# Output centring folded into the value weights and first states, and td1 on 32-column tiles

## The diff under test

- The piece cen goes, with its matrix `center` and its 16 matmuls. In its place fold2 takes the mean over j off the permuted Wv once, and the piece first takes it off the first state, for each group.
- first moves from ACT to DVE: a reduction over j, a wait of DVE for it, and one multiply-add that writes kv.
- gsq and gn read bonus in SBUF in place of a bank; bonus has a buffer of its own; bonus waits for gn of the group before, G for gate of the group before, gu for gn.
- td1 uses weights of 128x32: eight matmuls in place of four.
- maa is written as two pieces, maaa and maab; y waits for w0 to w3 of the group before in place of w3.
- The orders are written out in full, without the turns, and the banks are one digit for each tile that TensorE opens (BANKS), chosen anew. Written out, TensorE's order is the old one without the 16 cen, with maaa maab for maa; ACT's is the old one without the 16 first; DVE's the old one with 16 first put in: for groups 3 to 12 between in2 and pt0 of the next group, ahead of sum, in3, fin and tm0; for group 15 between tm4 and sum of group 14. POOL's and SyncE's are the same.
- WARM is set anew: 168 ones-matmuls in place of 154.

```diff
-FILLS, FOLDS = 3, 26
+FILLS, FOLDS = 3, 30
...
-BANK = {"q": 6, "k0": 2, "k1": 3, "v0": 5, "v1": 7, "bias": 4, "s0": 6, "s1": 7, "s2": 2, "s3": 4, "t0": 7, "t1": 1, "t2": 2, "t3": 5, "a0": 3, "s4":
...
+BANKS = ("134670123456724031053670520716325421047125064134247171234571026713502715602347102103204715260431576257620657423601752061"
...
-WARM = {(0, "q"): 11, (0, "sc0"): 3, (0, "va1"): 3, (0, "rms"): 2, (0, "var0"): 2, (0, "maa"): 4, (0, "xp"): 2, (1, "o"): 2, (2, "mean0"): 2, (2,
-        "var0"): 2, (15, "sc1"): 3, (13, "var1"): 2, (15, "mean0"): 6, (13, "fr"): 1, (15, "V"): 2, (14, "gvar"): 3, (14, "mean1"): 6, (14, "var1"):
-        15, (15, "ga0"): 2, (14, "fr"): 28, (15, "cen"): 3, (15, "O"): 15, (15, "mean1"): 5, (15, "var1"): 8, (15, "fk"): 19, (0, "k0"): 3}
+WARM = {(0, "sc0"): 3, (0, "va1"): 2, (0, "var0"): 4, (0, "maaa"): 4, (0, "xp"): 4, (1, "o"): 2, (1, "w0"): 2, (14, "xp"): 3, (15, "sc1"): 3, (15, "o"): 2,
+(15, "mean0"): 5, (15, "var0"): 4, (15, "xp"): 3, (15, "V"): 6, (15, "coef"): 6, (14, "O"): 7, (14, "mean1"): 4, (14, "var1"): 13, (15, "ga0"): 7,
+(14, "fr"): 25, (15, "O"): 18, (15, "mean1"): 4, (15, "var1"): 7, (15, "fk"): 19, (0, "q"): 11}
...
-            bank = GROUP_BANK.get(g, {}).get(name, BANK[name])
+            bank = int(BANKS[len(use)])
...
-        rk, bonus, gsq, g_rs = z, gt, og, og
+        bonus = sb("bonus", [P, HALVES, T])
+        rk, gsq, g_rs = z, og, og
...
-                            last = mm(to[DD * i:DD * i + DD, 0:TH], w("td1", k), xm[:, (MIX * g) % XM, k, i * TH:(i + 1) * TH], start=(k == 0), stop=(k == 1))
+                            for d in range(2):
+                                at = DD * i + 32 * d
+                                last = mm(to[at:at + 32, 0:TH], w("td1", k, 32 * d, 32 * d + 32), xm[:, (MIX * g) % XM, k, i * TH:(i + 1) * TH],
+                                          start=(k == 0), stop=(k == 1))
...
-                elif piece == "cen":
-                    taken(pe, g, "red")
-                    mm(opened(g, "cen"), center[:, :], flat(bonus), start=True, stop=True).then_inc(filled_by(g, "cen"), 1)
...
-                elif piece == "first":
-                    wait(sc, st_made, g, 0)
-                    wait(sc, s0_in, g, 16)
-                    fn(kv[:, :, :, 0], s0_sb[:, :, :, :].rearrange("p j h b -> p j (h b)"), ACT.Copy).then_inc(first_made.sem, 1)
...
-                    ready(sc, g - 1, "cen")
+                    taken(sc, g - 1, "G")
...
-                    ready(sc, g, "cen")
-                    fn(flat(gsq), bank(g, "cen"), ACT.Square).then_inc(gsq_made.sem, 1)
+                    taken(sc, g, "red")
+                    fn(flat(gsq), flat(bonus), ACT.Square).then_inc(gsq_made.sem, 1)
...
-                    taken(sc, g, "cen")
+                    wait(sc, gn_made, g, 1)
...
+                    ve.wait_ge(folded.sem, FOLDS - 4)
+                    for k in range(2):
+                        for m in range(HALVES):
+                            stt(w("Wv", k, m * P, m * P + P).rearrange("p (j h) -> p j h", j=RH), wv_mean[:, k, m, :].unsqueeze(1).broadcast_to([P, RH, HP]),
+                                -1.0 / RH, vb[:, k, m * P:m * P + P].rearrange("p (j h) -> p j h", j=RH), ALU.mult, ALU.add).then_inc(folded.sem, 1)
...
-                    ready(ve, g - 1, "w3")
+                    for n in range(FM // 2):
+                        ready(ve, g - 1, f"w{n}")
...
+                elif piece == "first":
+                    wait(ve, st_made, g, 0)
+                    wait(ve, s0_in, g, 16)
+                    flat_s0 = s0_sb[:, :, :, :].rearrange("p j h b -> p j (h b)")
+                    nc.vector.tensor_reduce(s0_mean[:, :], flat_s0.rearrange("p j c -> p c j"), AX.X, ALU.add).then_inc(s0_summed.sem, 1)
+                    wait(ve, s0_summed, g, 1)
+                    stt(kv[:, :, :, 0], s0_mean[:, :].unsqueeze(1).broadcast_to([P, RH, HALVES * GB]), -1.0 / RH, flat_s0,
+                        ALU.mult, ALU.add).then_inc(first_made.sem, 1)
...
-                    taken(ve, g, "G")
+                    wait(ve, gn_made, g, 0)
...
-                    tt(flat(og), bank(g, "cen"), flat(g_rs), ALU.mult).then_inc(freed_by(g, "cen"), 1)
+                    tt(flat(og), flat(bonus), flat(g_rs), ALU.mult).then_inc(gn_made.sem, 1)
```

More of the change, by code:

```diff
@@ L91 @@
[L91 to L110, removed]
@@ L119 @@
-2:pt2 1:nm0 2:in3 1:sx0 1:z 2:pt0 0:gn 2:mx4 2:mx5 1:tm0 0:og 1:tm1 2:mx6 1:tm2 1:tm3 2:in4 0:res 2:mx7 2:in5 0:hm1 2:in6 2:in7 3:mask 2:pt6 0:ct1
-2:pt4 2:at0 0:hv1 1:tm4 2:at1 1:kv0 1:st0 2:y 1:kv1"""
-DVE_ORDER = """2:ysum 4:nm1 3:kv2 3:st1 2:yn 3:st2 1:mx0 1:mx1 3:kv3 4:sx1 3:kv4 4:xf0 4:xf1 3:st3 3:st4 3:kv5 1:mx2 1:mx3 3:st5 3:kv6 2:fold1 3:kv7 1:in0 2:fold2
-3:st6 2:x1 2:hm0 2:ct0 3:st7 2:hv0 3:gate 3:bonus 2:nm0 1:in1 2:sx0 2:z 1:in2 1:pt0 3:sum 1:in3 4:fin 2:tm0 2:tm1 2:tm2 3:gn 2:tm3 1:mx4 2:tm4 3:og
@@ new lines @@
+0:first 0:at1 1:mx0 1:mx1 1:mx2 0:y 1:mx3 0:ysum 0:yn 1:in0 0:fold1 0:fold2 1:in1 1:in2 0:x1 1:in3 0:hm0 1:mx4 0:ct0 1:mx5 0:hv0 0:nm0 1:in4 1:pt2
+1:pt0 0:sx0 0:z 1:mx6 1:in5 0:tm0 0:tm1 1:mx7 0:tm2 1:at0 1:in6 1:in7 1:pt4 0:tm3 1:pt6 2:mask 0:tm4 1:at1 1:y 0:kv0 0:kv1 0:st0 1:ysum 0:st1 1:yn
+2:mx0 0:kv2 0:kv3 0:kv4 0:st2 2:in0 0:kv5 2:mx1 2:mx2 0:kv6 0:st3 0:st4 0:kv7 2:in1 0:st5 2:mx3 0:st6 1:x1 0:gate 0:st7 1:hm0 0:bonus 2:in2 1:ct0
+0:sum 1:hv0 2:pt2 1:nm0 2:in3 1:sx0 1:z 2:pt0 0:gn 2:mx4 2:mx5 1:first 1:tm0 0:og 1:tm1 2:mx6 1:tm2 1:tm3 2:in4 0:res 2:mx7 2:in5 0:hm1 2:in6 2:in7
@@ new lines @@
+3:mask 2:pt6 0:ct1 2:pt4 2:at0 0:hv1 1:tm4 2:at1 1:kv0 1:st0 2:y 1:kv1 2:ysum 0:nm1 1:kv2 1:st1 2:yn 1:st2 3:mx0 3:mx1 1:kv3 0:sx1 1:kv4 0:xf0 0:xf1
+1:st3 1:st4 1:kv5 3:mx2 3:mx3 1:st5 1:kv6 1:kv7 3:in0 1:st6 2:x1 2:hm0 2:ct0 1:st7 2:hv0 1:gate 1:bonus 2:nm0 3:in1 2:sx0 2:z 3:in2 3:pt0 1:sum
+2:first 3:in3 0:fin 2:tm0 2:tm1 2:tm2 1:gn 2:tm3 3:mx4 2:tm4 1:og 3:mx5 3:in4 3:mx6 3:pt2 3:mx7 3:in5 1:res 3:in6 4:mask 3:in7 1:hm1 3:pt6 3:pt4 3:at0
+1:ct1 1:hv1 3:at1 2:kv0 2:kv1 2:st0 3:y 3:ysum 1:nm1 2:kv2 2:st1 3:yn 2:st2 4:mx0 4:mx1 2:kv3 1:sx1 2:kv4 1:xf0 1:xf1 2:st3 2:st4 2:kv5 4:mx2 4:mx3
@@ new lines @@
+2:st5 2:kv6 2:kv7 4:in0 2:st6 3:x1 3:hm0 3:ct0 2:st7 3:hv0 2:gate 2:bonus 3:nm0 4:in1 3:sx0 3:z 4:in2 3:first 4:pt0 2:sum 4:in3 1:fin 3:tm0 3:tm1
+3:tm2 2:gn 3:tm3 4:mx4 3:tm4 2:og 4:mx5 4:in4 4:mx6 4:pt2 4:mx7 4:in5 2:res 4:in6 5:mask 4:in7 2:hm1 4:pt6 4:pt4 4:at0 2:ct1 2:hv1 4:at1 3:kv0 3:kv1
+3:st0 4:y 4:ysum 2:nm1 3:kv2 3:st1 4:yn 3:st2 5:mx0 5:mx1 3:kv3 2:sx1 3:kv4 2:xf0 2:xf1 3:st3 3:st4 3:kv5 5:mx2 5:mx3 3:st5 3:kv6 3:kv7 5:in0 3:st6
+4:x1 4:hm0 4:ct0 3:st7 4:hv0 3:gate 3:bonus 4:nm0 5:in1 4:sx0 4:z 5:in2 4:first 5:pt0 3:sum 5:in3 2:fin 4:tm0 4:tm1 4:tm2 3:gn 4:tm3 5:mx4 4:tm4 3:og
@@ new lines @@
+5:mx5 5:in4 5:mx6 5:pt2 5:mx7 5:in5 3:res 5:in6 6:mask 5:in7 3:hm1 5:pt6 5:pt4 5:at0 3:ct1 3:hv1 5:at1 4:kv0 4:kv1 4:st0 5:y 5:ysum 3:nm1 4:kv2 4:st1
+5:yn 4:st2 6:mx0 6:mx1 4:kv3 3:sx1 4:kv4 3:xf0 3:xf1 4:st3 4:st4 4:kv5 6:mx2 6:mx3 4:st5 4:kv6 4:kv7 6:in0 4:st6 5:x1 5:hm0 5:ct0 4:st7 5:hv0 4:gate
+4:bonus 5:nm0 6:in1 5:sx0 5:z 6:in2 5:first 6:pt0 4:sum 6:in3 3:fin 5:tm0 5:tm1 5:tm2 4:gn 5:tm3 6:mx4 5:tm4 4:og 6:mx5 6:in4 6:mx6 6:pt2 6:mx7 6:in5
+4:res 6:in6 7:mask 6:in7 4:hm1 6:pt6 6:pt4 6:at0 4:ct1 4:hv1 6:at1 5:kv0 5:kv1 5:st0 6:y 6:ysum 4:nm1 5:kv2 5:st1 6:yn 5:st2 7:mx0 7:mx1 5:kv3 4:sx1
@@ new lines @@
+5:kv4 4:xf0 4:xf1 5:st3 5:st4 5:kv5 7:mx2 7:mx3 5:st5 5:kv6 5:kv7 7:in0 5:st6 6:x1 6:hm0 6:ct0 5:st7 6:hv0 5:gate 5:bonus 6:nm0 7:in1 6:sx0 6:z 7:in2
+6:first 7:pt0 5:sum 7:in3 4:fin 6:tm0 6:tm1 6:tm2 5:gn 6:tm3 7:mx4 6:tm4 5:og 7:mx5 7:in4 7:mx6 7:pt2 7:mx7 7:in5 5:res 7:in6 8:mask 7:in7 5:hm1 7:pt6
+7:pt4 7:at0 5:ct1 5:hv1 7:at1 6:kv0 6:kv1 6:st0 7:y 7:ysum 5:nm1 6:kv2 6:st1 7:yn 6:st2 8:mx0 8:mx1 6:kv3 5:sx1 6:kv4 5:xf0 5:xf1 6:st3 6:st4 6:kv5
+8:mx2 8:mx3 6:st5 6:kv6 6:kv7 8:in0 6:st6 7:x1 7:hm0 7:ct0 6:st7 7:hv0 6:gate 6:bonus 7:nm0 8:in1 7:sx0 7:z 8:in2 7:first 8:pt0 6:sum 8:in3 5:fin
```

203 lines of the change are left out of this document (145 added, 58 removed), and 28 rows, old and new, of tables (BANK, GROUP_BANK, OPENS).

## The computation

```python
# layer 1; state = ctx, sx = token shift of the layer norm xa
xxx = tanh((xa + sx * maa_x) @ maa_w1)             # 5 blocks of 32: the low rank
xm  = xa + sx * (maa_stack + xxx @ maa_w2)         # five mixes: xk, xw, xv, xr, xg
w   = exp(-exp(time_decay + tanh(xw @ td_w1) @ td_w2))
r, k, v = xr @ Wr.T, xk @ Wk.T, xv @ Wv.T
g   = silu(xg @ Wg.T)
s   = state[:, 2:10]                               # first state, 8 x 8 per head
for t in tokens:
    a   = k_t[..., :, None] * v_t[..., None, :]
    out = einsum('bhi,bhij->bhj', r_t, u * a + s)
    s   = a + w_t[..., :, None] * s
m  = out.mean over the 8 channels of a head        # the centring
va = ((out - m) ** 2).mean(...)
og = (out - m) / sqrt(va + 1e-05) * gn_w + gn_b
x1 = x + og * g @ Wo.T
# then a second layer norm and a channel mix: sigmoid(xr2 @ Wfr.T) * (relu(xk2 @ Wfk.T)**2 @ Wfv.T)
```

## The kernel as it stood

| | |
|---|---|
| time, median of 3 runs | 1021.75 us (1021.67 to 1021.78) |
| span of the profiled execution | 1021.2 us |
| TensorE busy | 989.1 us, 97% |
| ACT busy | 756.3 us, 74% |
| DVE busy | 723.5 us, 71% |
| POOL busy | 483.4 us, 47% |

### One profiled run, no edit

The page is one execution under the profiler, slowest core; times in us unless marked ns, Lnnn a source line. Parts: engine busy times, 40 slices in busy tenths (PEclk is TensorE's granted clock), DMA queues, the critical chain, the costliest instruction groups (busy, mean ns, idle before and its releaser), DMA issues.

```text
span 1021.2 us, 19227 instructions
## 1 busy us (share of the span) xinstructions
PE 989.1 (97%) x6914; PEld 740.5 (73%) x6914; DVE 723.5 (71%) x1275; ACT 756.3 (74%) x2034; POOL 483.4 (47%) x391
## 2 busy tenths in 40 slices
...
DMA packets 37662, 60.95 MB, mean 60 GB/s; under 512 B 10496, under 2 KB 13888, under 8 KB 37440
## 3 DMA queue, kind: packets, MB, share of 16 engines
...
## 4 chain that ended last, share of the span: by engine, by line
PE 88%; ACT 5%; DVE 4%; issue 2%; POOL 1%; DMA 0%; POOLq 0%; SPq 0%; DVEq 0%; ACTq 0%
PE psum L457 37%; PE psum L566 10%; PE psum L483 6%; PE psum L490 6%; PE psum L528 5%; PE psum L462 3%; PE psum L514 3%; PE psum L540 3%; PE psum L636 3%; PE psum L596 2%; PE psum L646 2%; PE psum L584 1%; PE psum L649 1%; ACT probs L712 1%; PE psum L642 1%
## 5 line engine op out<-in xcount | busy, mean ns | idle before, releaser
L1080 POOL TENSOR_TENSOR rs<-st,rr 128x512 f32<-128x512 f32 x128 | 188.8, 1485 | 232.9 <-DVE st L1011 228.3
L1055 POOL TENSOR_TENSOR probs<-probs,rsum 128x512 f32<-128x512 f32 x128 | 145.3, 1137 | 177.8 <-DVE rsum L900 177.0
L712 ACT ACTIVATE probs<-psum,neg_max 128x128 f32<-128x128 f32 x512 | 180.6, 396 | 17.3 <-DVE neg_max L895 16.9
L684 ACT ACT_TABLE_LOAD x129 | 165.5, 1283 | 2.2
L1011 DVE TENSOR_TENSOR_SCAN st<-decay,kv 128x512 f32<-128x512 f32 x128 | 162.6, 1280 | 1.3 <-POOL rs L1080 1.1
L457 PE MATMUL psum<-xm,w_sb 128*128 128x256 f32 x512 | 122.4, 386 | 0.3
L712 ACT ACTIVATION_READ_ACCUMULATOR probs<-psum,neg_max 128x1 f32 x512 | 120.9, 236 | 0.0
L457 PE MATMUL psum<-y,w_sb 128*128 128x256 f32 x512 | 115.5, 382 | 0.4 <-ACT probs L712 0.3
L457 PEld LDWEIGHTS psum<-xm,w_sb 128*128 128x128 f32 x512 | 95.2, 191 | 27.2 <-issue 12.0
L566 PE MATMUL psum<-hid,w_sb 128*128 128x256 f32 x512 | 114.3, 380 | 0.2 <-ACT hid L741 0.2
L1063 POOL TENSOR_TENSOR xm<-tmp,xs 128x512 f32<-128x512 f32 x80 | 93.6, 1188 | 31.8 <-DVE tmp L989 29.5
...
## 6 DMA issues: line engine op xcount, KB each, us to landing
vb<-vr SPq DMA_DIRECT2D x128, 256.0 KB, 7.5
...
```

The source lines that it names most:

```text
L684: sc.preload_act_table_set(table)
L712: last = fn(probs[:, u % PROBS, n, :], bank(g, f"s{u}")[:, n * P:(n + 1) * P], ACT.Exp, bias=neg_max[:, u % PROBS, n:n + 1], accum_out=sum ...
L1055: tt(probs[:, u % PROBS, :, :], probs[:, u % PROBS, :, :], rsum[:, u % PROBS, :].unsqueeze(2).broadcast_to([P, 4, KEYS]), ALU.mult).then_i ...
L1080: tt(rs[:, (RH * g + n) % RS, :], st[:, n % 2, :], flat(rr), ALU.mult).then_inc(rs_made.sem, 1)
```

## On the chip

New time over old: 0.9929, so faster.

The changed kernel takes 1014.27 us (median of 5 runs, 1013.41 to 1018.77) against 1021.75; ratio 0.9929, 95% interval 0.9902 to 0.9955. Run again later it took 1013.62 us (6 runs, 1012.85 to 1015.85), ratio 0.9921 (0.9909 to 0.9934). The forecast was 1011.8, with a range of 1007 to 1017.

A forecast was written before the change was run, and what follows sets the result against it. TensorE was taken to bound the middle (58.63 of 58.86 us busy), chains of short steps the start and end. Middle -4.55, start -1.1, end -2.4 and -1.9 sum to -9.95: 1021.75 to 1011.8 us, range 1007 to 1017.

The forecast's parts named there:

- The end: Groups 14 and 15, after the middle: O of group 14 2.4 us earlier, then gvar of group 15 1.9 us earlier.
- The first step of the middle: Without cen, xp waits for th from ACT's second tanh, so it starts 0.35 us earlier, not 1.05, in groups 2 to 14.
- The second step: From xp to sc1: tm3 also comes 0.35 us earlier, so the period becomes about 58.5 us; 13 x 0.35 = -4.55 us.
- a sign of being wrong: Middle periods: the forecast counts as wrong if the period falls by a full microsecond, stays, or shows a clock below 1.00.
- gn and gsq read SBUF in place of PSUM: 0: Group norm: moving the input of gn and gsq from PSUM to SBUF was put at 0 us.
- The other PSUM banks I take at 0: Newly chosen banks: each previous tenant traced is read out before xp, td1 or sc1 come, so 0 us.
- The start: First groups: three ones-matmuls fewer before k0 -0.65, more before the first xp +0.15, cen of group 0 gone -0.6; together -1.1 us.
- the gain of group 2: The first of the thirteen 0.35 us gains at xp, counted by the forecast in the middle's -4.55 us.
- A: Middle periods: new idle before every xp drops the clock, 1.6 us thirteen times, +20.8, to 1032.6 us; chance 0.07.
- B: Middle periods: TensorE's whole 1.05 us of cen is saved, 13 x 0.70 more, to 1002.7 us; chance 0.06.
- C: Middle periods: td1 gets dearer by 0.60 us, sc1 comes no earlier and the middle gains nothing, 1016.6 us; chance 0.08.
- D: End gives nothing of the 2.4 us because another wait holds DVE, and little at the start; about 1015 us; chance 0.14.

## Review

### Why the prediction was right, and where it was wrong

**The end: right.** -2.4 for O of group 14 measured -2.71, -1.9 behind it measured -1.90, by the steps foretold: gsq no longer waits for R(15), coef no longer for gn's bank. Putting a cen back takes most of it away (3.6 of 4.56 us by the estimate above).

**The first step of the middle: right.** "xp then starts 0.35 us earlier, not 1.05": 0.34. Ones in the gap cost nothing, so it was not TensorE's to give. td1 was right too at 0, though it saves nothing (0.58 us to x4 in either form, not 0.54); the trace again speaks against the rule cited there (the Trainium skill, TensorE: Matmul & The Clock Gate, The mechanism), by which it would have become dearer. The same section of the Trainium skill also lets a load go ahead into a background weight buffer, and that fits: td1's 16 weight loads take 0.38 us within the 0.64 of its matmuls.

**The second step: wrong.** "tm3 hangs on xp through tm0, POOL and tm2, so it also comes 0.35 us earlier." It came 0.06 us earlier, and the period nearly stayed, which the prediction itself had named as a sign of being wrong. From maab's start to tm3's start it is, in us:

| | maab to tm3 | period |
|---|---|---|
| before | 6.46 | 58.86 |
| after | 6.40 | 58.82 |
| after, first moved | 6.32 | 58.74 |
| after, inverse root in PSUM | 6.21 | 58.64 |
| after, both | 6.12 | 58.55 |
| forecast (6.46 - 0.35) | 6.11 | 58.5 |

So 0.28 of the 0.34 us was lost in two terms that the prediction put at 0. "gn and gsq read SBUF in place of PSUM: 0" was worth 0.18 per period: the operand's place was taken as free, with GpSimd busy next to it and tm3 right behind it. And "first" was taken as 0.5 us, covered by 2.10 us of idle ahead of tm0. It is 1.2 us with its reduction; VectorE's cover held, but the queue behind it was looked at on VectorE only. in3 and fin go on to GpSimd, whose fin stands ahead of xm0. There the cover was 1.34 us, and 1.00 with xp 0.34 us earlier (the wait ahead of xm0 once first is moved), less than first's 1.2: 0.08 per period. The ten periods from group 2 to 12 gave -0.61 in place of -3.5. The -1.71 of the two rows together holds 0.72 us of the bank wait between groups 13 and 14, a term that "The other PSUM banks I take at 0" had left out.

**The start: -2.13 for -1.1 (-1.45 with the gain of group 2).** The 0.65 us of the three ones shows at sc0 (6.56 us after q's start instead of 6.97, with a q 0.23 longer) but not at xp of group 0. The -2.72 of the stretch from group 1 to 2 holds the k1 at the lower clock, 3.39 us against 1.99, which the forecast named as a possible -2 and which isn't there in every execution. The rest of that stretch, -1.3, is more than the -0.6 put down for cen of group 0 and the -0.35 of group 2; the runs do not tell its parts apart. The stretch from group 0 to 1 is 0.2 us longer than before in this profile, with the slow y, and 0.9 us shorter in the seven runs without it.

**Rivals of the prediction.** A (the clock drops in each period): the granted clock of the middle is 1.00 with the wait of 0.64 us in every period, against the report cited for it (the Trainium skill, TensorE: Matmul & The Clock Gate, A second HAM failure mode: psum-queue depth-cycling). B: xp waited for th as said. C, no gain in the middle, was nearly right in its outcome and wrong in its cause: td1 cost nothing. D: the end gave all of it. In the medians the gain is 7.48 us, in the spans 8.40, for 9.95. The total stayed within 2.5 us of the forecast because in the spans the start and the end gave 0.9 us more than foretold, against 2.5 less in the middle (the gain of group 2 counted with the start). That is in good part luck: 1.40 us of the start are the clock of k1 in the one profiled execution of the kernel before, and 0.72 of the middle a bank wait that the forecast had not looked at.
